# Two-layer graph network: whole chunks of the matrix on alternate queues, and some sums moved ahead of the gate product

**Profile.** The page is one execution under the profiler, slowest core; times in us unless marked ns, Lnnn a source line. Parts: engine busy times, 40 slices in busy tenths (PEclk is TensorE's granted clock), DMA queues, the critical chain, the costliest instruction groups (busy, mean ns, idle before and its releaser), DMA issues. The chain is left out here.

```text
span 2621.1 us, 26274 instructions
## 1 busy us (share of the span) xinstructions
PE 2537.7 (97%) x8362; PEld 1529.3 (58%) x8362; DVE 1732.0 (66%) x1903; ACT 1419.7 (54%) x1611; POOL 1961.3 (75%) x1649
## 2 busy tenths in 40 slices
PE   6999999999999999999999999999999999999997
PEld 3555655565566566656666566665656565666443
DVE  4776776577757765775667556575566565666786
ACT  4666675467556655574546644465444466554123
POOL 4777698669877988698878878779778688786132
PEclk9999999999999999999999999999999999999999
DMA  9999998879979997898889889898897988777996
GB/s 264 261 259 266 234 242 246 203 175 236 271 183 228 237 255 201 211 255 220 213 239 205 210 200 246 221 216 195 208 242 189 238 192 196 195 211 185 299 290 148
DMA packets 495025, 588.82 MB, mean 225 GB/s; under 512 B 18340, under 2 KB 453544, under 8 KB 494888
## 3 DMA queue, kind: packets, MB, share of 16 engines
q10 hardware_dynamic: 242896, 315.59, 47.1%
q1 hardware_dynamic: 251992, 271.55, 42.6%
HBM read 548.80 MB, written 38.27 MB: 224 GB/s over the span
## 5 line engine op out<-in xcount | busy, mean ns | idle before, releaser
L1028 DVE TENSOR_TENSOR sq_all<-lg,sq_all 128x1024 f32<-128x1024 f32 x512 | 624.1, 1219 | 724.2 <-ACT lg L663 723.9
L863 PE MATMUL lg<-q_sb,k_sb 128*128 128x512 f32 x3072 | 948.9, 444 | 25.4 <-DVE sq_all L1028 24.6
L882 PE MATMUL acc<-sq_all,m_sb 128*128 128x512 f32 x2048 | 967.4, 595 | 0.0
L1021 DVE STREAM_TRANSPOSE adjT<-nat 128x1024 f32<-128x1024 f32 x784 | 943.0, 1225 | 30.2 <-DMA nat<-in_adj 25.0
L663 ACT ACTIVATE lg<-lg,small 128x1024 f32<-128x1024 f32 x512 | 554.9, 1084 | 590.4 <-PE lg L863 575.0
L863 PEld LDWEIGHTS lg<-q_sb,k_sb 128*128 128x128 f32 x3072 | 581.7, 190 | 321.8 <-issue 178.5
L484 POOL TENSOR_TENSOR degp<-degp,adjT 128x512 f32<-128x512 f32 x496 | 637.4, 1285 | 66.4 <-DVE adjT L1021 24.5
L486 POOL TENSOR_TENSOR degp<-degp,adjT 128x512 f32<-128x512 f32 x496 | 636.6, 1283 | 38.9
L490 POOL TENSOR_TENSOR adj_lo<-adjT,adj_hi 128x1024 fp32r<-128x1024 f32 x210 | 497.8, 2377 | 218.1 <-ACT adj_hi L670 217.7
L659 ACT ACTIVATE sq_all<-adjT 128x1024 f32<-128x1024 f32 x512 | 538.0, 1051 | 102.7 <-DVE adjT L1021 89.4
L882 PEld LDWEIGHTS acc<-sq_all,m_sb 128*128 128x128 f32 x2048 | 384.7, 189 | 291.4 <-issue 254.5
(11 more groups left out here) (105 smaller groups left out, 766.5 us busy)
## 6 DMA issues: line engine op xcount, KB each, us to landing
nat<-in_adj SPq DMA_DIRECT2D x392, 512.0 KB, 7.5
nat<-in_adj ACTq DMA_DIRECT2D x392, 512.0 KB, 10.2
k_sb<-k_split ACTq DMA_DIRECT2D x56, 1024.0 KB, 10.5
m_sb<-messages ACTq DMA_DIRECT2D x56, 512.0 KB, 11.5
y_s<-y_split SPq DMA_DIRECT2D x21, 512.0 KB, 14.3
k_split<-k_sb SPq DMA_DIRECT2D x8, 1024.0 KB, 8.8
q_split<-sT SPq DMA_DIRECT2D x14, 512.0 KB, 10.5
q_sb<-q_split ACTq DMA_DIRECT2D x14, 512.0 KB, 11.2
```

What stands on the lines that cost most here:

```text
L863: last = nc.tensor.matmul(lg[g % 2][:, bank(slot)], k_sb[j % 2][:, kp, tile_at(2 * t.v + slot)], q_sb[:, qp, bank(h)], start=(kp == 0 and ...
L882: last = nc.tensor.matmul(acc[:, bank(h)], m_sb[j % 2][:, tile_at(2 * t.v + slot)], sq[g % SQR][:, bank(slot)], start=(at in (0, V) and sl ...
L1021: nc.vector.transpose(adjT[t.n % RING][:, :].rearrange("p (k c s) -> p k c s", k=2, s=BLK), nat[ch.buf][:, :, 2 * t.v * BLK:(2 * t.v + 2) ...
L1028: nc.vector.tensor_tensor(sq[g % SQR][:, :], lg[g % 2][:, :], sq[g % SQR][:, :], ALU.mult).then_inc(gated, 1)
```

**Timings so far.**

- time, median of 3 runs: 2614.44 us (2610.47 to 2619.76)
- the profiled execution's own time: 2622.86 us
- its span: 2621.1 us, mean granted clock 0.987
- TensorE (PE) busy: 2537.7 us
- VectorE (DVE) busy: 1732.0 us
- ScalarE (ACT) busy: 1419.7 us
- GpSimd (POOL) busy: 1961.3 us
- moved by DMA: 588.82 MB, mean 225 GB/s

**Reference program.**

```python
messages = x @ W_msg + b_msg
q, k = messages @ W_q, messages @ W_k
probs = sigmoid(q @ k.T / sqrt(128) + gate_bias)
aggregated = (probs * adj * adj) @ messages
updated = relu(concat([x, aggregated], 1) @ W_upd + b_upd)
x = layernorm(x + layernorm(updated) * gamma + beta)

a_hat = adj + I
d = rsqrt(sum(a_hat, -1))
h = ((a_hat * d[:, None] * d[None, :]) @ x) @ W + b
out = layernorm(x + relu(h))
```

**Change tried.**

`load_chunk` takes `who` (0 for SP, 1 for ScalarE) in place of the parts. The first four chunks are loaded in halves as before. From the fifth on, even chunks are loaded whole by SP's queue, odd ones whole by ScalarE's; the waits ahead of a load stay in both programs. On VectorE, where a visit's sum is due in a step and the step before already opened the next visit on the same bank, the sum is issued ahead of the step's gate product in place of behind it; the other sums stay behind it.

```diff
--- before.py
+++ after.py
@@ -291,8 +291,11 @@
         def pairs(t):
             return t.rearrange("p (w t) -> p w t", w=2)
 
-        def load_chunk(eng, n, parts):
+        def load_chunk(eng, n, who):
             ch = plan.chunks[n]
+            if n >= NAT and n % 2 != who:
+                return
+            parts = range(A) if n >= NAT else (2 * who, 2 * who + 1)
             for a in parts:
                 src = adj[ch.block * RB:(ch.block + 1) * RB, ch.col * CW + a * (CW // A):ch.col * CW + (a + 1) * (CW // A)]
                 eng.dma_start(nat[ch.buf][a * BLK:(a + 1) * BLK, :, :],
@@ -411,7 +414,7 @@
                     sp.dma_start(dst, by_slot(f_o[c % 2][a * BLK:(a + 1) * BLK, :])).then_inc(out_done[c % 2], DMA)
 
             load_x(0)
-            load_chunk(sp, 0, (0, 1))
+            load_chunk(sp, 0, 0)
             sp.dma_start(gb_col[:, :], gate_bias.rearrange("(a b) -> a b", b=1).to_broadcast([P, 1])
                          ).then_inc(const_in, DMA)
             for dst, src in ((w_1, W1), (w_ut, W_upd[0:D, :]), (w_ub, W_upd[D:2 * D, :])):
@@ -421,15 +424,15 @@
                              ).then_inc(const_in, DMA)
             load_x(1)
             for n in range(1, NAT):
-                load_chunk(sp, n, (0, 1))
+                load_chunk(sp, n, 0)
             for step in range(STEPS):
                 rg, at = divmod(step, RANGE)
                 if step == GATES:
-                    load_extra(sp, (0, 1))
+                    load_extra(sp, 0)
                 for t in plan.tiles_of[step]:
                     if t.v == V - 1 and (n := plan.chunks[t.chunk].then) >= 0:
                         sp.wait_ge(turned, t.n + 1)
-                        load_chunk(sp, n, (0, 1))
+                        load_chunk(sp, n, 0)
                 if step == 1:
                     keep_chunk(0)
                 if (c := at_pro("keep", step - V)) is not None:
@@ -632,7 +635,7 @@
                 n = plan.chunks[t.chunk].then
                 if t.v == V - 1 and n >= 0:
                     act.wait_ge(turned, t.n + 1)
-                    load_chunk(act, n, (2, 3))
+                    load_chunk(act, n, 1)
 
             def m_columns(c):
                 act.wait_ge(mt_ps, c + 1)
@@ -738,7 +741,7 @@
             for dst, src in ((w_q, W_q), (w_k, W_k), (w_msg, W_msg)):
                 act.dma_start(dst[:, :], src).then_inc(first_in, DMA)
             act.dma_start(bm_col[:, :], b_msg.rearrange("(d o) -> d o", o=1)).then_inc(first_in, DMA)
-            load_chunk(act, 0, (2, 3))
+            load_chunk(act, 0, 1)
             act.wait_ge(made, 5)
             act.wait_ge(wt_ps, 1)
             nc.scalar.activation(in_h[7][:, 3 * D:5 * D], lg[1][:, 0:2 * D], ACT.Copy).then_inc(wt_rd, 1)
@@ -746,11 +749,11 @@
             nc.scalar.activation(w_g, lg[1][:, 0:D], ACT.Copy).then_inc(wg_rd, 1)
             m_columns(0)
             q_hi(0)
-            load_chunk(act, 1, (2, 3))
+            load_chunk(act, 1, 1)
             k_hi(0)
-            load_chunk(act, 2, (2, 3))
+            load_chunk(act, 2, 1)
             square(0)
-            load_chunk(act, 3, (2, 3))
+            load_chunk(act, 3, 1)
             act.wait_ge(const_in, 8 * DMA)
             for t in plan.hops_of[0]:
                 if t.split >= 0:
@@ -786,7 +789,7 @@
                 if (c := at_mid("evac1", step)) is not None:
                     evacuate(c, 1)
                     if c == NC - 1:
-                        load_extra(act, (2, 3))
+                        load_extra(act, 1)
                         nc.scalar.activation(warm[:, :], eps_col[:, :], ACT.Sqrt)
                 if (c := at_mid("relu", step)) is not None:
                     relu(c)
@@ -1155,10 +1158,15 @@
                     if t.v == V - 1:
                         closing.setdefault(step + 1, []).append(t.visit)
             for step in range(STEPS):
+                reopened = [visits[t.visit].before for t in plan.hops_of[step - 1] if t.v == 0] if step > 0 else []
+                for w in closing.get(step, ()):
+                    if w in reopened:
+                        add_hop(w)
                 if step < GATES:
                     gate(step)
                 for w in closing.get(step, ()):
-                    add_hop(w)
+                    if w not in reopened:
+                        add_hop(w)
                 turn_to(first_tile(step + 1) + LEAD, step)
                 if (c := at_pro("xt_rd", step)) is not None:
                     x_columns(c)
```

**After the run.** The edit cost 2.4% of the run time.

The kernel got slower: 2682.11 us median (2681.24 to 2684.22), against 2615.57 us (2610.47 to 2619.76) for the kernel before on the same chip. The ratio is 1.0235, with a 95% interval of 1.0212 to 1.0259. (A recorded ratio can differ by up to 0.2% from the quotient of the two medians beside it.)

A forecast was written before the change was run, and what follows sets the result against it. TensorE, busy 97% of the span, was taken to set the time where the change acts. From 2614.4 us, less 5 for the sums and 1 for the loads, the forecast was 2608 us, range 2594 to 2625.

The forecast's parts named there:

- The sums: Sums issued ahead of VectorE's gate product: 5 us gain, from two TensorE waits for a PSUM bank, 7.3 us together.
- The loads: Whole chunks through one queue from the fifth on: still in time nearly always; 1 us of gain, 8 us either way.
- the same bytes move: Chunk loads: same bytes in the same 392 transfers on each queue, landing 7.5 us (SP) or 10.2 us (ScalarE) after issue.
- The few waits: VectorE waited for a chunk only twice, 22.4 us in all; late gate products cost TensorE at most 14.1 us.
- The way to slower that was named: ScalarE held by four-transfer bursts or odd chunks late: 98 reloads at 0.25 us, 25 us less 5, ending at 2634 us.
- Busy time of TensorE: TensorE busy 97% of the span; without added or removed work, only its waits and the stretches before and after move.

**Why the prediction was wrong.**

The kernel was forecast to be 6 us faster, at 2608 us, and took 2682 us. Moving the sums was judged rightly, the loads were not.

**The sums.** Forecast: 5 us of gain, because two waits of TensorE for a bank of PSUM, 7.3 us together, would nearly go. With the sums moved alone these waits fell to 1.6 us and the kernel took 0.9960 of the time before, about 10 us less. The mechanism was right. It was worth more than forecast because TensorE, standing less between the 193rd and the last gate product, was also busy 5.7 us less there, at a granted clock of 1.00 for 0.99.

**The loads, the step that failed.** Forecast: a whole chunk through one queue still lands in time nearly always, since the same bytes move, a transfer lands in 7.5 to 10.2 us, four buffers stand ready and VectorE had waited for a chunk only twice; 1 us of gain, 8 us either way. Measured: the loads cost 77 us (2682.1 less the 2605.1 that the moved sums alone would give), or 68 us by the traces.

*The main cause:* a whole chunk given to one queue is delivered slower (below), and it keeps the engine that issues its four transfers in those issues. In the kernel after most of the loss reached TensorE by the second way: ScalarE was held, and everything that waits for ScalarE came late. Chunks that landed late for VectorE were the smaller part. This is shown by experiments in the first two of the three stages and by the trace alone in the third:

- *Up to the 193rd gate product, 22 us against the sums moved alone.* VectorE's waits for chunks grew by 11 us, ScalarE's waits for its own issues in front of sigmoids from 3.5 to 26.8 us. With ScalarE's burst of four cut in two pairs the second kind was gone from this stage, and 12.8 us came back.
- *From there to the last gate product, 18.7 us.* ScalarE waited 77 us for its own issues, against 18 us with the sums moved alone. In the two kernels that took chunk transfers away from ScalarE (all chunks by SP's queue; three parts of each by SP's and one by ScalarE's) it waited under 1 us and the stage lost only 1.7 and 0.5 us, although VectorE waited 21.0 and 9.6 us for chunks.
- *Behind the last gate product, 27.6 us.* No wait of VectorE is put down to a chunk here. The trace leads to ScalarE: its 45 issues in this stage took 70 us together, where 43 took 20 before, and the waits of TensorE for a turned tile grew from 6.1 to 21.6 us. VectorE's waits for GpSimd's part of the last layer's row work, which comes behind ScalarE's, grew by the same 15.5 us (10.6 to 26.1). For ScalarE directly TensorE waited another 4.0 us, and 8 us are its clock, as told below. With halves again in this stage alone, the issues took 20 us and the stage 208.5 us, for 210.5 before.

Between the 193rd and the last gate product it looks like this (start and length of what ScalarE does, kernel after). A pair of issues took 0.9 us before; these four took 4.88 us, and the sigmoid behind them waited:

```profile
1313.98 1.06 ACT L673 ACTIVATE adj_hi<-adjT 128x1024 fp32r<-128x1024 f32 x1 [0.32 <-PE hop_ps L922]
1314.01 4.88 ACTq L301 DMA_DIRECT2D nat<-in_adj  x4
1318.94 1.09 ACT L666 ACTIVATE lg<-lg,small 128x1024 f32<-128x1024 f32 x1 [3.89 <-issue]
```

And in the last stage, from four issues of ScalarE over its norm and scaling, GpSimd and VectorE to an idle TensorE (the 18.63 us hold the 8.35 us of issues and, ahead of them, the time until the buffer was free):

```profile
2548.58 8.35 ACTq L301 DMA_DIRECT2D nat<-in_adj  x4
2556.98 3.19 ACT L690 ACTIVATE degp<-degp,nmr,rs 128x128 f32<-128x128 f32 x8 [18.63 <-issue]
2562.27 2.34 POOL L566 TENSOR_TENSOR rows_sb<-rows_sb,vec_all 128x1024 f32<-128x1024 f32 x1 [13.15 <-ACT rows_sb L723]
2564.64 1.23 DVE L1100 SCALAR_TENSOR_TENSOR rows_sb<-rows_sb,m_sb 128x1024 f32<-128x1024 f32 x1 [8.73 <-POOL rows_sb L566]
2569.44 2.93 PE L915 MATMUL hop_ps<-adjT,agg_col 128*128 128x512 f32 x3 [7.96 <-DVE adjT L1024]
```

Both halves of the forecast's argument missed something:

- *Same bytes is not same supply.* With the DMA engines taken all the time (share 1.07 to 1.12), they delivered 288 GB/s over the first 120 us behind the last gate product when every chunk was split over both queues, 260 GB/s when chunks went whole to alternate queues, and 217 GB/s when all went through SP's queue. Near the first late chunk it was 217 to 232 GB/s for 281 and 339 before. Every trace has the same difference inside it: added up by microsecond, with the share above 1, the means by kernel and stage are 211 to 243 GB/s for the microseconds in which one of the two queues moved almost all data, in the kernel before too, and for those in which both did 301 to 320 GB/s with chunks in halves and 236 to 276 GB/s otherwise. The landing times of 7.5 and 10.2 us held only for two transfers in a row on each of two queues; by SP's queue it became 12.6 us. Where ScalarE issues no chunk at all this poorer supply is the cause: with all chunks by SP's queue it cost 24.0 us up to the 193rd gate product and 44.6 us behind the last one, against before.
- *The few waits said that the supply was enough, not by how much.* VectorE's two waits for chunks were what was left with two transfers in a row on each queue. They told nothing of how long ScalarE would be kept by four.

**The way to slower that was named.** ScalarE held in its issues or odd chunks late, 98 reloads at 0.25 us: 25 us, less 5 us for the sums. The way was right and is the one that the kernel took; its price was too low by a factor of about three. The forecast counted being held and landing late as one risk with one price; they were two.

**A cost behind the waits.** Busy time of TensorE was taken as fixed. Behind the last gate product the same 581 matmuls kept it busy 190.89 us at a granted clock of 0.97 before, and 198.84 us at 0.92 after (last-stage stretches of before and of after; columns as above, busy times of PE first):

```profile
2411.00:2622.00 211.00, 190.89 (x581) 95.64 (x579) 158.87 (x303) 50.60 (x145) 56.22 (x157) 0.97 0.93 243
```

```profile
2442.00:2680.00 238.00, 198.84 (x581) 99.63 (x580) 159.42 (x303) 50.71 (x145) 56.33 (x157) 0.92 0.94 217
```

8 us of the 27 lost there are TensorE at a lower granted clock, not the waits themselves.

**What stays open.** Why a chunk through one queue moves slower with all engines taken. The queue alone was not separated from what goes with it here: with halves, groups 0 and 2 of 32 partitions, then 1 and 3, were under way together, and through one queue they follow each other as 0, 1, 2, 3. One queue that loads 0, 2, 1, 3 would tell the two apart and was not tried. That the order matters somehow is shown by the kernel whose ScalarE loaded its parts in the order 2, 3, 0, 1: it was slower again, 1.0352 of before. It is open, too, how much of the length of ScalarE's issues comes of the four in a row and how much of the poorer supply, which leaves more ahead of them in the queue. Behind the last gate product the two were only taken back together, and there the supply is a strong rival: the kernels that freed ScalarE of all or half of its chunk issues still lost 44.6 us against before and 29.6 us against the sums moved alone, then with VectorE waiting 22.9 and 15.8 us for chunks. The stages are read from one execution of each kernel.

**What to carry to other kernels.**

Keep bursts of transfers out of the program of an engine that others wait for: with earlier transfers still under way, a single issue here took 4 us and more in place of 0.5, and the engine did nothing else in that time. Look for that price not only in front of the busiest work but also in small side work, such as the scaling of rows, that stands in the same program. Where a stream of loads is near the rate that the kernel needs, split each unit evenly over both queues: given whole to alternate queues, the same bytes were delivered 10% slower here at full DMA share (260 for 288 GB/s), and given to one queue 25% slower (217). And ask of a wait that was short how long it will be under the new order of issues; its length before does not say.

**What the runs showed of the hardware.**

That a DMA share above 1 says nothing of the rate was not expected: at 1.07 to 1.12 the engines delivered 217, 260 or 288 GB/s of the same 512 KB transfers, by how these were given to the two queues.

The Trainium skill, DMA: Bandwidth & Descriptors, section Issuing engines are not separate DMA queues, says that transfers begun by different engines run on the same 16 DMA engines and that using several issuers "will only save the time on the sequencer it takes to initiate the DMA". By that rule all chunks through SP's queue would have cost nothing but SP's own time. The traces agree on the first half, the share of the 16 engines being full in either case (1.12 and 1.07); on the second they differ, 217 GB/s against 288 GB/s in the same stage, and the measurement decides.
